# First attention's head rows: read from DRAM in 4 KB runs instead of whole 16 KB rows

### What does this kernel compute?

```python
N, L, H, heads, dh = 4, 256, 128, 16, 8      # the shapes it was written for; here 8 sequences of 512
Q = X @ Wq + bq;  K = X @ Wk + bk;  V = X @ Wv + bv
Q = Q.reshape(N, heads, L, dh)               # a plain reshape: head h takes 32 whole tokens
K = K.reshape(N, heads, L, dh)
V = V.reshape(N, heads, L, dh)
scores = einsum('neax,nebx->neab', Q * scale, K * scale)
A = softmax(scores, axis=2)
Out = einsum('neab,neax->neax', A, V).reshape(N, L, H) @ Wo + bo
```

### What was edited?

Every read of 16 rows becomes two transfers. Each 16 KB row is seen as four runs of 4 KB; the first transfer takes runs 0 and 2 of all 16 rows, the second runs 1 and 3. The same bytes go to the same places. The semaphore counts double from 48 to 96 for the six transfers of each tensor, and the two waits follow.

```diff
-        a_in = [Signal(f"attn_spread_{l}", 3 * 16) for l in "qk"]
+        a_in = [Signal(f"attn_spread_{l}", 6 * 16) for l in "qk"]
...
-                eng.dma_start(rows_in[16 * g:16 * g + 16, :],
-                              head_d[t, 256 * g:256 * g + 256, :].rearrange("(x g) t -> x (g t)", g=16)
-                              ).then_inc(a_in[t].sem, 16)
+                for a in range(2):
+                    eng.dma_start(rows_in[16 * g:16 * g + 16, :].rearrange("x (b a z) -> x b a z", b=2, a=2)[:, :, a, :],
+                                  head_d[t, 256 * g:256 * g + 256, :].rearrange("(x b a g) t -> x b a (g t)", b=2, a=2, g=4)[:, :, a, :]
+                                  ).then_inc(a_in[t].sem, 16)
...
-                pe.wait_ge(a_in[0].sem, a_in[0].at(b, 48))
+                pe.wait_ge(a_in[0].sem, a_in[0].at(b, 96))
...
-                po.wait_ge(a_in[1].sem, a_in[1].at(b, 48))
+                po.wait_ge(a_in[1].sem, a_in[1].at(b, 96))
```

### What did one profiled run look like?

The page is one execution under the profiler, slowest core; times in us unless marked ns, Lnnn a source line. Parts: engine busy times, 40 slices in busy tenths (PEclk is TensorE's granted clock), DMA queues, the critical chain, the costliest instruction groups (busy, mean ns, idle before and its releaser), DMA issues.

```text
span 3359.9 us, 91252 instructions
## 1 busy us (share of the span) xinstructions
PE 2739.7 (82%) x39796; PEld 1438.0 (43%) x39796; DVE 1874.9 (56%) x3509; ACT 1387.7 (41%) x3035; POOL 646.9 (19%) x700
## 2 busy tenths in 40 slices
PE   3488888897878978788887879888788897887977
PEld 1375225642266413664236532375224742256412
DVE  4445675465653766537655466545575465654355
ACT  1243444435334363343633436344354434444252
POOL 0131121221121211312113121131122211112210
PEclk8699889998899988999879988799888998899987
DMA  3201222012320123203131122211222012320111
GB/s 102 62 15 48 46 64 49 14 48 48 66 48 11 48 49 73 47 4 82 39 76 22 49 42 58 50 22 49 46 58 54 14 48 47 64 46 12 62 27 32
DMA packets 224670, 154.72 MB, mean 46 GB/s; under 512 B 179208, under 2 KB 206088, under 8 KB 216592
## 3 DMA queue, kind: packets, MB, share of 16 engines
q1 hardware_dynamic: 210832, 126.85, 16.0%
q10 hardware_dynamic: 13440, 22.03, 3.9%
HBM read 107.85 MB, written 41.21 MB: 44 GB/s over the span
## 4 chain that ended last, share of the span: by engine, by line
PE 64%; DVE 18%; DMA 7%; issue 6%; ACT 3%; SPq 1%; ACTq 1%; DVEq 0%; POOL 0%
PE bank L955 7%; PE bank L664 5%; PE bank L1017 4%; PE bank L943 4%; PE bank L556 4%; PE bank L892 4%; PE bank L683 3%; PE bank L883 3%; PE bank L884 3%; PE bank L620 3%; DMA heads_scratch<-arenaB 3%; PE bank L996 3%; PE bank L1031 2%; PE bank L679 2%; PE bank L650 2%
## 5 line engine op out<-in xcount | busy, mean ns | idle before, releaser
L1261 ACT ACTIVATE arenaB<-bank,arenaB 128x512 f32<-128x512 f32 x512 | 346.9, 685 | 234.2 <-DVE arenaB L1684 227.9
L1684 DVE TENSOR_REDUCE arenaB<-bank 128x2 f32<-128x1024 f32 x256 | 311.5, 1222 | 227.2 <-PE bank L943 227.2
L1464 DVE TENSOR_TENSOR arenaB<-bank,W 128x256 f32<-128x256 f32 x384 | 159.7, 423 | 339.9 <-PE bank L664 334.3
L664 PE MATMUL bank<-arenaB 64*64 64x64 f32 x6144 | 249.3, 234 | 68.5 <-DVE arenaA L1508 51.3
L1409 DVE SCALAR_TENSOR_TENSOR arenaA<-bank,W,arenaA 128x511 f32<-128x511 f32 (+2 forms) x384 | 286.5, 748 | 22.8 <-ACT arenaA L1102 4.7
L955 PE MATMUL bank<-arenaB 128*1 128x512 f32 x1024 | 274.1, 629 | 22.3 <-DVE arenaB L1689 22.3
L683 PE MATMUL bank<-arenaB 64*64 64x64 f32 x6144 | 251.5, 235 | 30.8 <-DVE arenaB L1464 16.6
L556 PE MATMUL bank<-W 128*128 128x512 f32 x548 | 275.2, 642 | 0.0
L943 PE MATMUL bank<-arenaA,arenaB 48*128 48x512 bf16 x512 | 172.7, 428 | 122.0 <-DMA arenaA<-heads_scratch 113.1
L1874 POOL TENSOR_TENSOR arenaB<-arenaB,arenaA 128x512 f32<-128x512 f32 x120 | 152.1, 1273 | 618.2 <-DMA arenaA<-comb_scratch 377.3
L664 PEld LDWEIGHTS bank<-arenaB 64*64 64x64 f32 x6144 | 222.6, 147 | 92.8 <-DVE arenaA L1508 59.0
(11 more groups left out here) (230 smaller groups left out, 5129.2 us busy)
## 6 DMA issues: line engine op xcount, KB each, us to landing
arenaA<-comb_scratch SPq DMA_DIRECT2D x24, 1280.0 KB, 9.1
l_scratch<-arenaB SPq DMA_DIRECT2D x32, 512.0 KB, 2.7
arenaB<-gamma_scratch SPq DMA_DIRECT2D x16, 640.0 KB, 7.9
arenaB<-eg_scratch SPq DMA_DIRECT2D x32, 256.0 KB, 9.8
A<-l_scratch SPq DMA_DIRECT2D x512, 4.0 KB, 1.8
arenaB<-x_scratch SPq DMA_DIRECT2D x512, 4.0 KB
arenaA<-eg_scratch SPq DMA_DIRECT2D x16, 512.0 KB, 7.5
arenaB<-gamma_scratch SPq DMA_DIRECT2D x16, 384.0 KB, 5.7
```

The lines of the kernel that those rows point to most:

```text
L664: mm = pe.matmul(cell(bank, res_half(e, g), q), L[c][s, q, :], T[s, q, :], start=True, stop=True)
L1261: ex = sc.activation(Ering[i % 8], ps[PAIR_BANK[p % 3] + t][:, :], ACT.Exp, bias=mcol[:, i % 8:i % 8 + 1], scale=-1.0, accum_out=zcol[:, i ...
L1464: ve.tensor_tensor(Wm[:, 4 * g:4 * g + 4, :], group(bank, g).rearrange("a (q t) -> a q t", q=4), mask, ALU.mult).then_inc(w_ev.sem, 1)
L1684: ve.tensor_reduce(mcol[:, 2 * (p % 4):2 * (p % 4) + 2], both(bank), AX, ALU.min).then_inc(a_m.sem, 1)
```

### How long did it take before?

| What | Value |
|---|---|
| median of 3 runs | 3367.95 us (3360.6 to 3378.8) |
| time of the profiled execution | 3361.72 us, span 3359.9 us |
| TensorE (matmul) busy | 2739.7 us, 82% of the span |
| VectorE busy | 1874.9 us, 56% |
| ScalarE busy | 1387.7 us, 41% |
| GpSimd busy | 646.9 us, 19% |
| DMA engines, mean share of the q1 / q10 queues | 16.0% / 3.9% |
| chain that ended last | PE 64%, DVE 18%, DMA 7%, issue 6%, ACT 3% |
| same chain, store to the heads scratch | 3% of the span |

### What was expected?

A DMA chain of last q store and last q read, not TensorE or whole-run bandwidth, was taken to set the pace before the first scores; 8 x 2.0 = 16 us off gave 3352 us, 8 in 10 between 3334 and 3372.

### Did it help?

The kernel now needs 0.65% less time.

The changed kernel took 3345.35 us (median of 7 runs, 3342.38 to 3350.48) against 3367.82 us (3360.6 to 3378.8) for the kernel before in the same comparison. The ratio is 0.9935, with a 95% interval of 0.9915 to 0.9954, a gain of 22.5 us. The profiled execution has a span of 3348.6 us (3359.9 before).

What follows compares the result with a forecast made beforehand.

Steps and rivals of the forecast that it cites:

- sum of 2.0 us in each of 8 sequences: Before the first attention's first scores: 2.0 us gained per sequence, 8 x 2.0 = 16 us off, as what follows shifts whole.
- its one gain: Last q read before the first scores: about 3.6 us for 5.87, less 0.32 us issue, a gain of 2.0 us.
- term that was set to zero: Last q head part's store to DRAM, 11.84 us, kept; shorter k reads may let it through sooner, nothing added.
- Where the change acts: Between q/k projections and first score matmul, 8 sequences: q store, then q read; k not last; TensorE idle 113.1 us.
- The step that failed: Last group of 16 q rows: long runs, not bytes, cost about half of 5.87 us; about 3.6 us with shorter runs.
- the comparison with transfers to 128 partitions: For the q reads: 16-run group lands in 6.7 us, 256 KB in 2 KB rows in 2.9 us; difference credited partly.
- The extra issue: In the q reads' queue: one more issue ahead of the last run costs 0.32 us per sequence.

### Why the forecast time was right and its reasons were not

The forecast was 3352 us (3334 to 3372), 16 us off, from a sum of 2.0 us in each of 8 sequences. The kernel took 3345.35 us, 22.5 us less, and TensorE's wait for the q reads fell by 15.3 us, 1.9 us per sequence. The place held. That the sum came out near is luck: its one gain did not come, and a term that was set to zero brought the whole. Below, times "after the split" run from the end of VectorE's last split of q, as means of the first seven sequences unless said otherwise; the gate stores are three small stores of the next sequence's gates that SyncE's queue issues right behind the k reads, and the eighth sequence has none.

- **Where the change acts: right.** The chain ran from the last q store over the last q read to the first scores, and k was not last. In every run with a clear ratio TensorE's wait for the q reads moved the same way: up by 19.0 us at a ratio of 1.0063 (1.0044 to 1.0082), down by 20.4 us at 0.9935 and by 28.2 us at 0.9911. The 15.3 us of wait are about the lower end of what the interval allows (0.46% of 3367.8 us is 15.5 us); the other 7 us of the median are not assigned, as the runs of before spread over 18 us. TensorE's clock goes along with that spread: of nine executions of the kernel before, the fastest (3356.84 us) had a mean granted clock of 0.902 and the slowest (3379.18 us) of 0.890, and the two profiled executions had 0.895 before and 0.901 after. In the first sequence before, TensorE stood idle from 383.2 to 396.9 us, and its granted clock was 0.50 (1.2 GHz) from 388.5 to 405 us. The time at 0.50 behind the first scores was 95.5 us over the 8 sequences before and 86.2 us with the change, but 107.2 us with the gate stores late, so it does not simply follow the wait.
- **The step that failed: that the last q read, 5.87 us, would take 3.6 us with 4 KB runs.** It grew: from the last issue to the scores 8.3 us on average over the 8 sequences, against 6.3 us before. The run length did not do that either: with only the k reads in 4 KB runs and q in whole rows it was 8.0 us, and with only the q reads in 4 KB runs 5.6 us, at a ratio of 1.0009 (0.9991 to 1.0026). The last q read is now issued at 8.4 us after the split in place of 12.7 us, while gate stores have yet to land. The longest 4 KB packet of the q reads took 6.2 us in the seven sequences with gate stores, and at most 0.64 us in the eighth. In the eighth, where little else is in flight, the q groups land about 1.9 us apart as whole rows (11.7, 13.7, 15.5 us after the split) and about 2.0 us apart per 256 KB as 4 KB runs (8.5 to 13.6 us for the six halves), and from the first q read's issue to the scores it took 8.4 us with whole rows and 9.5 us with the change. The run length does not set the rate of these reads; the comparison with transfers to 128 partitions did not carry over.
- **The term that was set to zero and carries the gain: the 11.84 us q store.** I kept it and noted that shorter k reads might let it through sooner. With the change the last q store lands 7.5 us after the last split in place of 12.7 us, and the first q read is issued at 3.5 us in place of 5.8 us. With the k reads alone in 4 KB runs the ratio was 0.9935 (0.9915 to 0.9955), the ratio of the whole change.
- **The extra issue: under-sized.** It was put at 0.32 us for one more issue. A 4 KB-run transfer takes 0.60 us to issue, so two cost 1.2 us where one of whole rows cost 0.32 us, 0.9 us more. This may be part of why 4 KB runs for q do not pay: with k alone in 4 KB runs TensorE waits 92.7 us, with k and q 97.8 us.

**The main cause.** The shorter k reads let q's stores through sooner: the last one lands at 7.5 us after the split in place of 12.7 us, and the k reads alone bring the whole change's ratio. k's reads (SyncE's queue) and q's stores (ScalarE's queue) share the same 16 DMA engines. A 16 KB run of k is one packet of 1.38 us on average; as 4 KB runs the packets take 0.20 us each. With the short ones the last q store packet is through 5.7 us after the split in place of 7.1 us. Whether the shorter packets or the doubled number of k transfers does this was not separated. The 1.4 us grow to 5.2 us at the landing because of the gate stores: q stores that are not through when these start land late. On average 231 of 768 q store packets were in that position before, 49 after. With the gate stores issued later and all reads in whole rows, the last q store landed at 7.7 us, and the kernel took 0.9911 (0.9879 to 0.9944) of the time before. So the hold by the gate stores is shown by a run, and by TensorE's wait in one profiled execution of each it is larger (28.2 us) than what the change gained (15.3 us); the intervals of the two ratios overlap. The change gains by getting q's stores past it, and by the earlier first q read, which the eighth sequence shows by itself (15.6 to 13.6 us with no gate store at all). Of the 5.2 us that the last q store gains only 1.9 us reach the scores in the other seven sequences, where the q reads now run beside the gate stores: their 4 KB packets took 0.73 us on average there and 0.53 us in the eighth.

How a store whose last packet is through at 7.1 us can land at 12.7 us is not read off any row: the rows give the hold and not its mechanism. The Trainium skill, page "DMA: Bandwidth & Descriptors", section "Queues, rings and completion order", states that the semaphore increment "is a strongly ordered write (sow), which lands only after every earlier write from that SDMA engine, across its queues". By that rule the slow gate writes of one queue would hold back the q stores' signals in another, and the trace agrees: 12.7 us with them close behind, in six of seven sequences 0.2 us ahead of the first gate store to land, and 7.7 us with them late. The same section has each DMA engine alternate between its queues packet by packet, where a packet is several descriptors; that fits the q stores' last packet at 7.1 us beside 16 KB packets and 5.7 us beside 4 KB ones, but whether a packet of the trace is one of these no run here shows.

**Still open.** Which of the three gate stores is the slow one was not tried (two write 256-byte packets, one writes 4-byte pieces). With the gate stores late, the short k runs brought 1.8 us in the eighth sequence and 0.5 us in the other seven. In those seven the first scores came at 13.3 to 15.6 us, in two clusters; the late gate stores may catch the last q read in some of them, which no run isolates. In one sequence with the gate stores late and whole rows, the last packet of the q reads was through at 13.7 us and they landed at 17.8 us, where the other six took 1.1 to 1.3 us from the one to the other.

### What carries over to other kernels?

When a store lands 5 us after its last packet, look at what the other queue sends through the same DMA engines, at long runs ahead of it and at small writes to DRAM beside it, before reshaping the transfer that is waited for. Cut the long transfers of the queue that is not waited for, and move small DRAM stores that nobody needs soon behind the ones that a chain hangs on: here the second alone, in two lines, was worth 0.9%. A transfer's median time to landing taken from other shapes and other neighbours is a poor price for it.

### What did the runs show of the hardware that was not expected?

- The issue of a transfer of 16 x 2 runs costs its queue 0.60 us, one of 16 whole rows 0.32 us, and one of 16 half rows 0.38 us on ScalarE's queue.
- 16 KB rows and 4 KB runs to the same 16 partitions arrive at the same rate, about 256 KB in 2 us, in the undisturbed eighth sequence.
- A store on one queue can land 5 us late because of small stores on another: the last q store landed 12.7 us after the split with the first gate store issued 0.4 us after it, and at 7.7 us with that one issued 7.6 to 8.2 us after it.
- Waiting for all stores ahead of the first read, which takes no transfer away and adds none, cost 0.63% (ratio 1.0063, 1.0044 to 1.0082): the first q read is issued 6.0 us later, and the first scores come 2.6 us later.
- The gate stores slow reads as well: a 16 KB packet of the q reads took 2.4 us on average with them in flight and 1.8 us with them late.
- An issue on one queue is slower beside costly issues on the other: a q store's issue on ScalarE's queue took 0.48 us (median) in the kernel before and 0.60 us with only SyncE's k reads in 4 KB runs.
